# Three attention phases written out step by step instead of looping on the engines

### What is the reference?

```python
def reference(x, ctx_1024, ...):
    x = x + _L0_xattn_ref(_layernorm(x, axis=-1), ctx_1024, ctx_1024, ...)   # attention over the context
    x = x + _L0_ffn_ref(_layernorm(x, axis=-1), ...)                         # 8 experts, top 2 for each token, and a shared one
    x = x + _L1_xattn_ref(_layernorm(x, axis=-1), ctx_1024, ctx_1024, ...)   # attention over the context, window of 128
    x = x + _L1_ffn_ref(_layernorm(x, axis=-1), ...)                         # 2 self-attention units, mixed by a router; 8 experts, top 2 for each sequence
    return x

def _L0_xattn_ref(query, key, value, Wq, bq, Wk, bk, Wv, bv, Wo, bo):
    ...
    scores = jnp.einsum('bqhd,bkhd->bhqk', q, k) / np.sqrt(HEAD_DIM).astype(np.float32)
    probs = jax.nn.softmax(scores, axis=-1)
    out = jnp.einsum('bhqk,bkhd->bqhd', probs, v)
    out = out.reshape(B, -1, EMBED_DIM)
    return out @ Wo.T + bo
```

### Which lines change?

Every engine's program is written out for all steps, from the first to the last; the loop, the turn and all that was worked out from it are gone, so each wait and each address is a constant. The instructions that compute, their order and the semaphores stay as they were. The loops of the routing and expert phases stay.

```diff
-LOOP_FIRST = 5
-BODY = 8
...
-def steps(eng, n_steps, first_step, loop_first, program):
-
-    turns = (n_steps + first_step - loop_first) // BODY
-    last_loop = loop_first + turns * BODY
-    for i in range(first_step, loop_first):
-        program(i, None)
-    with eng.Fori(0, turns) as turn:
-        for i in range(loop_first, loop_first + BODY):
-            program(i, turn)
-    for i in range(last_loop, n_steps + 4):
-        program(i, None)
...
     first_step = -11 - lead - mix_lead
-    loop_first = LOOP_FIRST - lead + (BODY if U == 2 else 0)
...
-        def ub(per, i, turn, c=0):
-            return at(i, per * BODY, turn, per * i + c)
...
+        def ub(per, i, c=0):
+            return per * i + c
...
-        def ub_valid(i, turn):
-            return turn is not None or 0 <= i < N
...
+        def ub_valid(i):
+            return 0 <= i < N
...
-                        sp.dma_start(x_res[:, b, :], residual[bass.ds((m // U) * G + b + pos(turn, GPB * G), 1)].rearrange("b t d -> t (b d)")).then_inc(xr_loaded[b], 16)
...
+                        sp.dma_start(x_res[:, b, :], residual[bass.ds((m // U) * G + b, 1)].rearrange("b t d -> t (b d)")).then_inc(xr_loaded[b], 16)
...
-                    wait(pe, max_done, ub(4, i, turn, j - 1))
...
+                    wait(pe, max_done, ub(4, i, j - 1))
...
-                steps(pe, N, first_step, loop_first, program)
...
+                for i in range(first_step, N + 4):
+                    program(i)
```

More of the change, by code:

```diff
@@ L224, in attention_phase, with gr, fl, ug_valid @@
         STACK = 16 * 2 * len(Q_SLOTS)
[L227 to L235 removed]
+        def ub(per, i, c=0):
+            return per * i + c
+        def gr(per, m, c=0):
+            return per * (m // U + 1) + c
+        def fl(m, k, c=0):
+            return fidx(m, k) + 1 + c
         def flat(tile):
             return tile[:, :, :].rearrange("p u b -> p (u b)")
[L240 to L248 removed]
+        def ug_valid(m):
+            return 0 <= m < NM
+        def ub_valid(i):
+            return 0 <= i < N
         with nc.Block() as block:
@@ L281, in program @@
                     mn = (i + 7 + lead) // G - 1
-                    if U == 2 and (i + 7 + lead) % G == 0 and mn % U == 0 and ug_valid(mn, turn):
-                        wait_apart(sp, z_ready, gr(G, mn, turn), sp_passed)
-                        sp.dma_start(router["z"][bass.ds((mn // U) * G + pos(turn, GPB * G), G)].rearrange("b t d -> t b d"), x_in[:, 0, :, :]).then_inc(z_stored, 16)
+                    if U == 2 and (i + 7 + lead) % G == 0 and mn % U == 0 and ug_valid(mn):
+                        wait_apart(sp, z_ready, gr(G, mn), sp_passed)
+                        sp.dma_start(router["z"][bass.ds((mn // U) * G, G)].rearrange("b t d -> t b d"), x_in[:, 0, :, :]).then_inc(z_stored, 16)
@@ L286, in program @@
                     m = (i + 9) // G
-                    if mix is not None and (i + 9) % G == 0 and ug_valid(m, turn):
-                        wait_apart(sp, mixed, at(m, 2 * G * TOP, turn, G * TOP * (m + 1)), sp_passed)
-                        sp.dma_start(mix["dst"][bass.ds(m * G + pos(turn, 2 * G), G)].rearrange("b t d -> t b d"), x_in[:, m % 2, :, :]).then_inc(mix_stored[m % 2], 16)
+                    if mix is not None and (i + 9) % G == 0 and ug_valid(m):
+                        wait_apart(sp, mixed, G * TOP * (m + 1), sp_passed)
+                        sp.dma_start(mix["dst"][bass.ds(m * G, G)].rearrange("b t d -> t b d"), x_in[:, m % 2, :, :]).then_inc(mix_stored[m % 2], 16)
@@ L291, in program @@
                     m = (i + 11 + lead + mix_lead) // G
-                    if (i + 11 + lead + mix_lead) % G == 0 and ug_valid(m, turn) and m % U == 0:
+                    if (i + 11 + lead + mix_lead) % G == 0 and ug_valid(m) and m % U == 0:
                         g = m // U
                         if mix is not None and m >= 2:
-                            wait_apart(sp, mix_stored[m % 2], at(m, 16, turn, 16 * (m // 2)), sp_passed)
+                            wait_apart(sp, mix_stored[m % 2], 16 * (m // 2), sp_passed)
@@ L301, in program @@
+                        sp.dma_start(x_in[:, g % XR, :, :], src[bass.ds(g * G, G)].rearrange("b t d -> t b d")).then_inc(x_loaded[g % XR], 16)
                     m = (i + 11) // G
-                    if U == 1 and (i + 11) % G == 0 and ug_valid(m, turn):
+                    if U == 1 and (i + 11) % G == 0 and ug_valid(m):
                         if m >= 2:
-                            wait_apart(sp, fill_ready, fl(m - 2, 3, turn), sp_passed)
-                        sp.dma_start(ctx_in[:, m % 2, :, :], context[bass.ds(m * G + pos(turn, 2 * G), G)].rearrange("b t d -> t b d")).then_inc(ctx_loaded[m % 2], 16)
+                            wait_apart(sp, fill_ready, fl(m - 2, 3), sp_passed)
+                        sp.dma_start(ctx_in[:, m % 2, :, :], context[bass.ds(m * G, G)].rearrange("b t d -> t b d")).then_inc(ctx_loaded[m % 2], 16)
@@ L307, in program @@
                     m, stage = (i + 5) // G, (i + 5) % G
-                    if ug_valid(m, turn):
+                    if ug_valid(m):
                         half, r = stage // 2, stage % 2
                         if m >= 2:
-                            wait_apart(sp, st_ready, ub(4, 4 * m - 6 + 2 * half, turn), sp_passed)
-                        wait(sp, part3_done, at(m, 8, turn, 4 * m + 2 * r + KC))
+                            wait_apart(sp, st_ready, ub(4, 4 * m - 6 + 2 * half), sp_passed)
+                        wait(sp, part3_done, 4 * m + 2 * r + KC)
@@ L351, in product, with fill @@
                     return last
[L353 to L354 removed]
+                def fill(m, k):
+                    if not ug_valid(m) or not has(m, k):
                         return
@@ L360, in fill @@
                     back = 1 if (U == 2 and f % FPB == 0) else 2
-                    wait(pe, fill_freed, fl(m, k, turn, -back))
+                    wait(pe, fill_freed, fl(m, k, -back))
                     if k in (0, 1):
-                        wait(pe, n_ready, gr(G, m, turn))
+                        wait(pe, n_ready, gr(G, m))
                         for b in range(G):
@@ L391, in fill, with scores @@
                     last.then_inc(fill_ready, 1)
-                def scores(i, j, turn):
+                def scores(i, j):
                     k, b = i // G % 2, i % G
@@ L429, in weigh, with turn_normalised @@
                     last.then_inc(pv_done, 1)
-                def turn_normalised(i, turn):
+                def turn_normalised(i):
                     d = i - 2
-                    wait(pe, o_tok_done, ub(1, d + 1, turn))
-                    if ub_valid(i + 1, turn):
-                        wait(pe, mT_done, ub(1, i + 2, turn))
+                    wait(pe, o_tok_done, ub(1, d + 1))
+                    if ub_valid(i + 1):
+                        wait(pe, mT_done, ub(1, i + 2))
                     for c in range(KC):
@@ L444, in program @@
                     for j in range(4):
[L445 to L456, removed]
+                        if ub_valid(i + 2):
+                            scores(i + 2, j)
+                        if ub_valid(i):
+                            scores_turned(i, j)
+                        if j == 2 and ub_valid(d) and r not in (1, 2):
+                            turn_normalised(i)
+                        if j == 0 and ub_valid(d):
+                            wait(pe, o_un_done, ub(1, d + 1))
+                            if ub_valid(i):
+                                wait(pe, mT_done, ub(1, i + 1))
+                            wait(pe, y_bias_done, ub(1, d))
                             for q in range(H // HB):
@@ L459, in program @@
                             last.then_inc(o_turned, 1)
[L460 to L464, removed]
+                        if j == 1 and ub_valid(i + 1):
+                            wait(pe, mpart_done, ub(4, i + 2))
+                            wait(pe, mT_done, ub(1, i + 1))
+                            wait_apart(pe, o_tok_done, ub(1, d + 1), pe_passed)
                             pe.transpose(X[0:PARTS * H, 0:P // 2].bitcast(BF16), mparts[:, (i + 1) % 2, :, :].rearrange("p a h -> p (a h)"),
                                          identb[:, :]).then_inc(mT_ready, 1)
-                        if ub_valid(i - 1, turn):
-                            weigh(i - 1, j, turn)
-                        if j == 2 and ub_valid(d, turn) and r in (1, 2):
-                            turn_normalised(i, turn)
+                        if ub_valid(i - 1):
+                            weigh(i - 1, j)
+                        if j == 2 and ub_valid(d) and r in (1, 2):
+                            turn_normalised(i)
                         if r == 0:
                             if j == 0 and v_late:
-                                fill(m - 1, 9, turn)
-                            fill(m, FIRST_FILLS[j], turn)
+                                fill(m - 1, 9)
```

(137 more changed lines are left out.)

201 lines of the change are left out of this document (99 added, 102 removed).

### Where does the old version spend its time?

The page is one execution under the profiler, slowest core; times in us unless marked ns, Lnnn a source line. Parts: engine busy times, 40 slices in busy tenths (PEclk is TensorE's granted clock), DMA queues, the critical chain, the costliest instruction groups (busy, mean ns, idle before and its releaser), DMA issues. The chain is left out here.

```text
span 4240.8 us, 108288 instructions
## 1 busy us (share of the span) xinstructions
PE 3592.7 (85%) x32452; PEld 2892.1 (68%) x32453; DVE 2573.8 (61%) x5724; ACT 1710.2 (40%) x3522; POOL 1468.6 (35%) x2973
## 2 busy tenths in 40 slices
PE   5998993699899984888886599899999996579999
PEld 4666662589799973666664466667666674579998
DVE  4776767744344434776774467677676774964444
ACT  3554551133333332444453245454454543013333
POOL 2333337065233325555541333333332332501110
PEclk8999995599999996999998799999999998569999
DMA  8998984345222237999995789989999995433332
GB/s 120 147 146 131 145 126 149 119 97 114 71 75 76 75 88 138 169 166 163 171 153 96 87 115 116 117 109 119 107 117 115 113 117 85 143 97 93 95 93 85
DMA packets 719529, 493.82 MB, mean 116 GB/s; under 512 B 85082, under 2 KB 706522, under 8 KB 719338
## 3 DMA queue, kind: packets, MB, share of 16 engines
q1 hardware_dynamic: 683161, 438.57, 64.3%
q0 software_dynamic: 36176, 52.66, 5.0%
HBM read 192.79 MB, written 93.46 MB: 68 GB/s over the span
## 5 line engine op out<-in xcount | busy, mean ns | idle before, releaser
L539 ACT ACTIVATE mha_probs<-mha_ST 128x512 f32<-128x512 f32 x512 | 304.1, 594 | 384.4 <-PE mha_ST L414 382.1
L539 ACT ACTIVATE xattn_probs<-xattn_ST 128x512 f32<-128x512 f32 x512 | 303.9, 594 | 292.1 <-PE xattn_ST L414 291.4
L1567 DVE TENSOR_TENSOR experts_xT_lo<-experts_PX,experts_xT_hi 128x256 fp32r<-128x256 f32 x264 | 112.1, 424 | 481.8 <-ACT experts_xT_hi L1549 481.8
L1544 ACT ACTIVATE experts_hid<-experts_PH 128x512 f32<-128x512 f32 x264 | 157.9, 598 | 559.1 <-PE experts_PH L1504 559.1
L695 DVE TENSOR_REDUCE xattn_nmax<-xattn_S 128x4 f32<-128x512 f32 x512 | 346.4, 680 | 31.5 <-PE xattn_S L402 30.8
L695 DVE TENSOR_REDUCE mha_nmax<-mha_S 128x4 f32<-128x512 f32 x512 | 339.9, 681 | 31.8 <-PE mha_S L402 31.3
L1528 PE MATMUL experts_PY<-experts_wd_hi,experts_hT_hi 128*128 x1056 | 318.9, 302 | 0.1
L1528 PE MATMUL experts_PY<-experts_wd_lo,experts_hT_hi 128*128 x1056 | 297.5, 282 | 0.0
L1528 PE MATMUL experts_PY<-experts_wd_hi,experts_hT_lo 128*128 x1056 | 296.9, 281 | 0.0
L402 PE MATMUL mha_S<-mha_ks,mha_qs 96*128 96x128 bf16 x2048 | 214.5, 230 | 59.3 <-DMA mha_ks<-mha_k_parts 55.9
L414 PE MATMUL xattn_ST<-xattn_qs,xattn_ks 99*128 99x128 bf16 x2048 | 207.9, 225 | 63.3 <-DMA xattn_qs<-xattn_mT 63.3
(11 more groups left out here) (299 smaller groups left out, 10599.7 us busy)
## 6 DMA issues: line engine op xcount, KB each, us to landing
xattn_qs<-xattn_q_parts SPq DMA_DIRECT2D x384, 128.0 KB, 5.0
xattn_ks<-xattn_k_parts SPq DMA_DIRECT2D x384, 128.0 KB, 4.8
mha_qs<-mha_q_parts SPq DMA_DIRECT2D x384, 128.0 KB, 5.1
mha_ks<-mha_k_parts SPq DMA_DIRECT2D x384, 128.0 KB, 5.4
expert_rows_scratch<-experts_y_out SPq DMA_DIRECT2D x136, 128.0 KB, 1.9
xattn_ctx_in<-in_ctx SPq DMA_DIRECT2D x32, 512.0 KB, 5.6
x_scratch<-xattn_y_out SPq DMA_DIRECT2D x128, 128.0 KB, 4.9
route_x_in<-x_scratch SPq DMA_DIRECT2D x32, 512.0 KB, 4.5
```

Of the source, the lines that this page charges most:

```text
L539: act.activation(probs[:, i % 2, HB * j:HB * j + HB, :].rearrange("p h q -> p (h q)"), ST[j % 2][:, :], ACT.Exp, scale=float(HD) ** -0.5). ...
L1544: act.activation(hid[:, i % 2, :], PH[i % 2][:, :], ACT.Gelu).then_inc(gelu_done, 1)
L1567: dve.tensor_tensor(xT_lo[:, k, :, :].rearrange("p c t -> p (c t)"), PX[k][:, 0:D], xT_hi[:, k, :, :].rearrange("p c t -> p (c t)"), ALU.s ...
```

### What were the times without the change?

| | before |
|---|---|
| time, median of 3 runs | 4245.18 us (4237.62 to 4249.18) |
| profiled execution, span (its own time stands on the page only as this span) | 4240.8 us |
| PE busy | 3592.7 us (85%), 32452 instructions |
| PEld (weight loads) busy | 2892.1 us (68%) |
| DVE busy | 2573.8 us (61%) |
| ACT busy | 1710.2 us (40%) |
| POOL busy | 1468.6 us (35%) |
| instruction queues q8 and q14 | 125 packets of 2.05 MB, 67 packets of 0.54 MB |
| turned scores (L414), first to last start: `xattn0` and `xattn1` | 72.0 to 2293.2 us, with the first experts between |
| turned scores (L414), first to last start: `mha` | 2398.0 to 3567.6 us |

### Did it help?

The edit saved 0.53% of the run time.

| | before | after |
|---|---|---|
| time, median of 15 runs each | 4237.51 us (4215.02 to 4255.97) | 4213.52 us (4198.86 to 4228.26) |
| ratio, with its 95% interval | | 0.9947 (0.9932 to 0.9962) |
| span of the profiled execution | 4240.8 us | 4207.7 us |
| end of `xattn0`, by the first transpose of the routing phase | 681.2 us | 645.2 us |
| last turned scores of `xattn1` | 2293.2 us | 2257.1 us |

Some 24 us are gained, a fifth of what was forecast. In the two profiles the whole gain is there at the end of `xattn0`, 36.0 us; at the end of `xattn1` it is 36.1 us and at the end of `mha` 36.3 us.

What follows compares the result with a forecast made beforehand. It took TensorE (PE) to set the pace, the DMA engines close behind. Jumps of 98 us and slowed clock of 48 us, about 146 us, less a quarter, gave some 110 us won: 4133 us, range 4065 to 4200.

Steps and rivals of the forecast that it cites:

- PE sets the pace with the DMA engines close behind: Where the change acts: in `mha` PE busy 92.18 of 100 us, DMA share 0.90; in `xattn1` 86.99 and 1.11.
- a pause of 4.10 us in `mha` was the jump: At 2747.4 us in `mha` PE stands 4.10 us with no releaser before the scores, read as the loop's jump back.
- 24 turns cost 4.1 us each: The three attention loops have 6 + 5 + 13 turns, each costing 4.1 us of standing PE, 98 us in all.
- The sum of 98 us: 24 x 4.1 us over the three loops, said to fit in 89.5 + 73.7 us of idle time before the scores.
- The longest wait of 4.5 us: Longest waits before the scores, 4.4 and 4.5 us, cited beside the idle time that the 98 us of jumps should fit.
- a jump costs some 6 us with the slowed clock: At each loop end, 4.1 us of pause plus perhaps 2 us of slowed clock, about 146 us on PE's path.
- The clock's part, put at 2 us: After each jump the slowed clock stretches PE's loads, costing perhaps 2 us each time, 48 us in all.
- a quarter would be lost to the DMAs: DMAs catch up while PE stands, and a faster PE meets transfers sooner; a quarter off leaves some 110 us won.
- the loops' register arithmetic: Register arithmetic for the waits goes too, but most of it hides behind running matmuls; no size given.
- the longer code might not come in time: Slower case: some 230 more instruction packets, half holding PE 4.1 us, 470 us against 98 saved, about 4620 us; slower: 0.05.

### Why the prediction had the direction and not the size

The main cause of the gain: in the first attention phase, and in no other, PE's loop was fetched anew at each jump back, and PE stood still for it. In the profile of the kernel before, the branch at the end of a turn took 5.18 to 5.52 us there and 0.21 to 0.23 us in the two later phases. The kernel before moved 35 instruction packets on queue q8 between 190 and 490 us and paused for 3.44 us up to 188.03 us and four more times alike; written out, it has none of these pauses, and the phase ends at 645.2 instead of 681.2 us. With all loops kept and 256 waits that are already met put ahead of the first and the second phase, so that the code lies elsewhere, the packets are gone, the branches take 0.21 to 0.24 us, and the kernel takes 0.9956 (0.9936 to 0.9976) of the time before, against 0.9947 (0.9932 to 0.9962) with everything written out. By the profiles the moved loop brings 26 of the 36 us that writing out brings in the first phase; what brings the other 10 us is not shown.

- **That PE sets the pace with the DMA engines close behind** was half right. In `xattn0`, the first phase, PE took up the time given back: 1092 matmuls in 100 us at a clock of 1.00. In `xattn1` and `mha`, the second and the third, it went on waiting for the DMAs: with everything written out PE still stood 52.4 us for the stacked keys in `mha`, after 39.3 us before.
- **That a pause of 4.10 us in `mha` was the jump** is the step that failed. The row of the weight loads said "issue", and the matmul of the same line at the same time said that it waited 3.90 us for a DMA. It was the transfer of stacked keys, held back on the sync engine by a wait for a store. Written out, a pause at the same place of the eight steps is still 4.51 us, up to 2938.40 us. With the load of the next input, and its wait for the store, issued after the stacking transfers and all loops kept, PE's wait for these keys fell from 39.3 to 0.6 us.
- **That 24 turns cost 4.1 us each** took one place for all. The 24 turns have 21 jumps back, and in the profile of the kernel before five of them cost several us; the branches in `xattn1` and `mha` took 0.21 to 0.23 us each. The sum of 98 us fitted the idle time before the scores, 89.5 and 73.7 us, because that also held the DMA pauses of `mha` and many pauses of about 0.2 us, which are there without loops too: 57.8 us in 241 pauses, the longest 0.5 us. The longest wait of 4.5 us in the attention over the context was no jump either: it stands at the start of `xattn1`, where the matmul's row names the vector engine, and is 4.5 us written out too.
- **That a jump costs some 6 us with the slowed clock** was near the mark where there was one: 36 us for five jumps is 7.2 us each, of which some was not the fetch, since moving the loop brought only 26 us, or 5.2 us a jump. The clock's part, put at 2 us, was more: of the 36 us, 19 are PE's busy time, 524.1 and 505.1 us for the same matmuls at a mean granted clock of 0.93 and 0.96. With 424 waits that are already met put ahead of the third phase, so that its loop is fetched again, each jump costs 10.9 us and the kernel takes 1.0294 of its time. An estimate from the first phase: 21 such jumps at 5.2 to 7.2 us would have been 109 to 151 us, so the price was not the error, the count was.
- **That a quarter would be lost to the DMAs** has no part in the error: there was nothing to lose in the two later phases, which are as long as before: 1612.0 and 1611.9 us from the end of `xattn0` to the last turned scores of `xattn1`, 1169.7 and 1170.6 us in `mha`. So the loops' register arithmetic, which was expected to hide, shows no cost there. `xattn1` before and after, windows of nearly the same length with nearly the same matmuls:

```profile
1690.00:2294.00 604.00, 522.77 (x5617) 385.35 (x5615) 419.34 (x919) 295.90 (x599) 300.42 (x705) 0.93 1.03 158
```

```profile
1655.00:2258.00 603.00, 523.23 (x5643) 387.73 (x5639) 417.62 (x921) 296.02 (x602) 299.57 (x707) 0.93 1.01 160
```

- **That the longer code might not come in time** did not happen: the instruction queues q8 and q14 moved 206 and 142 packets in all where they had moved 125 and 67, 156 more and not 230, and the longest "issue" pause before the scores of `mha` was 0.5 us. Whether these packets slow other transfers stays open: with the load moved behind the stacking the third phase took 1166.2 us written out and 1135.3 us looped, one profile of each, with a longer wait for that load, 67.7 against 39.1 us, and a lower clock, 0.95 against 0.97.

### What carries over to other kernels?

Before pricing a loop's end, see whether the instruction queues move packets in that loop's stretch, and how long its branch takes in the trace. The two loops without packets jumped in 0.21 to 0.23 us here, and writing them out brought nothing. A pause with "issue" behind it on one row is looked up on the other engine row of the same instruction, and at the step where the body really begins, before it is called a jump. A pause that ends in a DMA wait may only move if the store, the load and the buffer behind it stay as they are: here 39.3 us for the keys became 40.1 us for the vector engine, and what was gained came with a clock of 0.97 instead of 0.93.

### What did the runs show of the hardware?

Where a loop lay in the program decided its cost. The loop of `mha`, 1598 instructions of PE, ran 850 us without an instruction packet, and with 212 instructions put in front of it fetched 90 packets in the same window and took 131 us longer. Which blocks are kept at a jump no run here shows. The Trainium skill (Runtime: NRT & Kernel Launch, "Instruction fetch mechanics") gives PE 128 KiB in blocks of 16 KiB; that a body of about 100 KB can stay agrees with that size, and its place among the blocks is not in that section. The loop of `xattn0` was in between: the same program was fetched at five of its five jumps in one profile, at four in another and at two in a third. A branch whose code was fetched took 3.77 to 5.52 us, and one whose code was at hand 0.21 to 0.24 us.
